# A four-layer graph network in one kernel: own rows of the attention layer weighed on GpSimd, one-hots turned in bf16, and the first convolution of layer 2 scaled behind its product

## The edit

In the first convolution of layer 2 the sums are copied from PSUM as they are, and multiplied by the left matrix alone. The product of the own rows with the right matrix and the bias go to a PSUM tile of their own and are copied to SBUF by ScalarE. VectorE then computes product times inverse degree plus own product, window by window, with the node on the partition, and ScalarE applies the ReLU. The load of the repeated inverse degrees goes. The second convolution is as before.

In layer 3 the product of own rows and self weights moves from VectorE to GpSimd. Windows 0 and 1 of a group still add the own rows by the identity product on TensorE; for windows 2 and 3 VectorE adds them to the PSUM sums, into an SBUF tile that the division then reads. The one-hots are turned from the bf16 complement (1 minus the one-hot) instead of from the 32-bit one-hots, and ScalarE's copy of the turned tile takes 1 minus the value.

```diff
     own, late, full = sb("own", [W, 4, G, D]), sb("late", [W, 4, G, D]), sb("full", [W, 2, G, D])
-    inv, mean_t = sb("inv", [P, 4, GN]), sb("mean_t", [P, 2, GN])
+    inv, mean_t = sb("inv", [P, 4, GN]) if last else None, sb("mean_t", [P, 2, GN])
     own_t = sb("own_t", [P, 2, GN])
...
         joined, kept = sems("inp_made"), sems("inp_kept")
-        mats = ("L2_f_lwT", "L2_f_rwT")
+        own_y, ps_own_y = sb("own_y", [W, 2, G, D]), ps("own_y")
+        own_product, own_kept, mixed = sems("own_product"), sems("own_kept"), sems("mixed")
         bias = 3
...
                 load_group(sp, own, table, own_in, i, c)
+                if not last:
+                    return
                 wait(sp, mean_sb, g - 4 + 1)
                 sp.dma_start(inv[:, c % 4, :], dram["inv_rows"].rearrange("(g n) -> g n", n=GN)[g].partition_broadcast(P)).then_inc(inv_in[c % 4], 16)
-                if last:
-                    wait(sp, resid, g - 4 + 1)
-                    load_group(sp, xs, dram["x2"], x_in, i, c)
-                    load_group(sp, inp, dram["inp"], x_in, i, c)
+                wait(sp, resid, g - 4 + 1)
+                load_group(sp, xs, dram["x2"], x_in, i, c)
+                load_group(sp, inp, dram["inp"], x_in, i, c)
 
...
                     sp.dma_start(group_rows(dram["inp"])[g], inp[:, r, :, :]).then_inc(out[r], 16)
-            steps(sp, [(9 if last else 5, store), (0, load)], 0, z.ng, NRING)
+            steps(sp, [(9 if last else 6, store), (0, load)], 0, z.ng, NRING)
             wait_stores(sp, z, out, 32)
...
                 dve.tensor_tensor(mean_t[:, c % 2, :], ps_sum[c % NS][:, 0:GN], inv[:, c % 4, :], ALU.mult).then_inc(mean_sb, 1)
-            stages = [(2, place), (2, self_edges), (3, mean)]
+
+            def mix(i, c):
+                g, r = group(i, c), c % 4
+                dve.wait_ge(product, g + 1)
+                dve.wait_ge(own_kept, g + 1)
+                wait(dve, stored, g - 4 + 1)
+                for w in range(G):
+                    ins = dve.scalar_tensor_tensor(new[:, r, w, :], ps_y[c % 2][0:W, w * D:(w + 1) * D], t["inv_in"][:, bass.ds(g * G + w, 1)],
+                                                   own_y[:, c % 2, w, :], ALU.mult, ALU.add)
+                ins.then_inc(mixed, 1)
+            stages = [(4, mix), (2, place), (2, self_edges)]
             if last:
...
                 act.wait_ge(turned, g + 1)
-                wait(act, product, g - 2 + 1)
+                wait(act, product if last else own_product, g - 2 + 1)
                 act.activation(own_t[:, c % 2, :], ps_own[:, 0:GN], ACT.Copy).then_inc(turned_sb, 1)
...
             else:
-                def relu(i, c):
+                def keep_products(i, c):
                     g, r = group(i, c), c % 4
...
                     act.activation(inp[:, r, :, :].rearrange("p w f -> p (w f)"), ps_inp[c % 2][0:W, :], ACT.Copy).then_inc(kept, 1)
-                    act.wait_ge(product, g + 1)
-                    act.activation(new[:, r, :, :].rearrange("p w f -> p (w f)"), ps_y[c % 2][0:W, :], ACT.Relu).then_inc(stored, 1)
-                stages = [listing, (4, relu), (3, copy_own)]
+                    act.wait_ge(own_product, g + 1)
+                    wait(act, mixed, g - 2 + 1)
+                    act.activation(own_y[:, c % 2, :, :].rearrange("p w f -> p (w f)"), ps_own_y[0:W, :], ACT.Copy).then_inc(own_kept, 1)
+
+                def copy_sum(i, c):
+                    g = group(i, c)
+                    act.wait_ge(summed, g + 1)
+                    wait(act, product, g - 2 + 1)
+                    act.activation(mean_t[:, c % 2, :], ps_sum[c % 2][:, 0:GN], ACT.Copy).then_inc(mean_sb, 1)
+
+                def relu(i, c):
+                    g, r = group(i, c), c % 4
+                    act.wait_ge(mixed, g + 1)
+                    flat = new[:, r, :, :].rearrange("p w f -> p (w f)")
+                    act.activation(flat, flat, ACT.Relu).then_inc(stored, 1)
+                stages = [listing, (3, copy_own), (3, copy_sum), (5, relu), (4, keep_products)]
             steps(act, stages, 0, z.ng, NRING)
...
                     ins.then_inc(joined, 1)
+                    wait(pe, own_kept, g)
+                    pe.matmul(ps_own_y[0:W, :].rearrange("p (w f) -> p w f", w=G), t["ones"][0:96, 0:W],
+                              t["bias3"][:, bias * D:(bias + 1) * D].unsqueeze(1).to_broadcast([96, G, D]), start=True, stop=False)
+                    for w in range(G):
+                        ins = pe.matmul(ps_own_y[0:W, w * D:(w + 1) * D], own_t[:, c % 2, w * W:(w + 1) * W], wts["L2_f_rwT"][:, :],
+                                        start=False, stop=(w == G - 1))
+                    ins.then_inc(own_product, 1)
+                    pe.wait_ge(mean_sb, g + 1)
+                    wait(pe, mixed, g - 2 + 1)
+                    for w in range(G):
+                        ins = pe.matmul(ps_y[c % 2][0:W, w * D:(w + 1) * D], mean_t[:, c % 2, w * W:(w + 1) * W], wts["L2_f_lwT"][:, :],
+                                        start=True, stop=True)
+                    ins.then_inc(product, 1)
+                    return
                 pe.wait_ge(mean_sb, g + 1)
-                wait(pe, joined if last else stored, g - 2 + 1)
+                wait(pe, joined, g - 2 + 1)
                 parts = [mean_t, own_t]
...
     own_in, x_in, out, state_out = sems("own_in", 4), sems("x_in", 4), sems("out", 4), sems("state_out", 4)
+    pool_step = sems("pool_step")
+    total, totalled = sb("total", [W, 2, HR]), sems("totalled")
     SPREAD = 448
     ps_split = ps_mix[1][0:3 * NJ, SPREAD:512].bitcast(BF16)
+    turned16 = ps_turn[0:W, 0:G * P // 2].bitcast(BF16)
     RDEN, TOP, DST = HF, HF + HEADS, HF + 2 * HEADS
...
                 wait(sp, summed, (g - 4 + 1) * G)
+                wait(sp, totalled, g - 4 + 1)
                 sp.dma_start(own[:, r, :, 0:HF], group_rows(dram["heads"])[g][:, :, 0:HF]).then_inc(own_in[r], 16)
...
                                pattern=[[3, NJ], [0, W]], channel_multiplier=-1).then_inc(picked, 1)
-            rounds(pool, [(10, lambda i, c: norm.power(pool, i, c)), (1, lambda i, c: gather.fetch(pool, i, c))], 0, z.ng, LONG)
+
+            def own_rows(i, c):
+                g, r = group(i, c), c % 4
+                wait_then_step(pool, own_scaled, g + 1, pool_step)
+                wait_then_step(pool, own_in[r], loaded_count(z, i, c, 4), pool_step)
+                pool.tensor_tensor(heads_of(own[:, r, :, 0:HF]), heads_of(own[:, r, :, 0:HF]),
+                                   own[:, r, :, HF:HR].unsqueeze(3).to_broadcast([W, G, HEADS, HID]), ALU.mult).then_inc(owned, 1)
+            rounds(pool, [(10, lambda i, c: norm.power(pool, i, c)), (6, own_rows), (1, lambda i, c: gather.fetch(pool, i, c))], 0, z.ng, LONG)
 
...
                     wait(dve, mixed, (g - 4 + 1) * 2)
-                dve.reciprocal(state[:, r, ws, RDEN:TOP], ps_sum[0:W, :, HF:HR]).then_inc(inverse, 1)
+                sums = ps_sum[0:W, :, 0:HR]
+                if half:
+                    dve.wait_ge(owned, g + 1)
+                    dve.tensor_tensor(total[:, :, :], sums, own[:, r, ws, :], ALU.add).then_inc(totalled, 1)
+                    dve.wait_ge(totalled, g + 1)
+                    sums = total[:, :, :]
+                dve.reciprocal(state[:, r, ws, RDEN:TOP], sums[:, :, HF:HR]).then_inc(inverse, 1)
                 dve.wait_ge(inverse, g * 2 + half + 1)
                 shape = [W, 2, HEADS, HID]
-                dve.tensor_tensor(heads_of(state[:, r, ws, 0:HF]), heads_of(ps_sum[0:W, :, 0:HF]),
+                dve.tensor_tensor(heads_of(state[:, r, ws, 0:HF]), heads_of(sums[:, :, 0:HF]),
                                   state[:, r, ws, RDEN:TOP].unsqueeze(3).to_broadcast(shape), ALU.mult).then_inc(divided, 1)
...
                                   ALU.mult).then_inc(own_scaled, 1)
-                dve.wait_ge(own_scaled, g + 1)
-                dve.wait_ge(own_in[r], loaded_count(z, i, c, 4))
-                dve.tensor_tensor(heads_of(own[:, r, :, 0:HF]), heads_of(own[:, r, :, 0:HF]),
-                                  own[:, r, :, HF:HR].unsqueeze(3).to_broadcast([W, G, HEADS, HID]), ALU.mult).then_inc(owned, 1)
 
...
                 wait(act, spread, g - 4 + 1)
-                act.activation(hot_t[:, c % 4, :, :].rearrange("p w e -> p (w e)"), ps_turn[0:W, :], ACT.Copy).then_inc(turned_sb, 1)
+                act.activation(hot_t[:, c % 4, :, :].rearrange("p w e -> p (w e)"), turned16, ACT.Copy, scale=-1.0, bias=1.0).then_inc(turned_sb, 1)
 
...
                 g = group(i, c)
-                pe.wait_ge(made, g + 1)
+                pe.wait_ge(masked, g + 1)
                 wait(pe, turned_sb, g)
                 for w in range(G):
-                    ins = pe.transpose(ps_turn[0:W, w * P:(w + 1) * P], hot[:, c % LONG, w, :], t["ident"][:, :])
+                    ins = pe.transpose(turned16[:, w * P:(w + 1) * P], not_hot[:, c % 2, w, :], ident16[:, :])
```

(6 more changed lines are left out.)

## The program it belongs to

```python
def _sage_conv(h, src, dst, lw, lb, rw, n_nodes):        # layer 2, called twice
    summed = segment_sum(h[src], dst, n_nodes)
    cnt = segment_sum(ones_like(dst), dst, n_nodes)
    agg = summed / maximum(cnt, 1.0)[:, None]
    return agg @ lw.T + lb + h @ rw.T
inp = x @ fc_w.T + fc_b
h = relu(_sage_conv(x, src, dst, f_lw, f_lb, f_rw, n_nodes))     # the first convolution
h = _sage_conv(h, src, dst, n_lw, n_lb, n_rw, n_nodes)
out = relu(h + inp)

# layer 3, 4 heads of 64
h = (x @ W).reshape(n, HEADS, HID)
e = leaky_relu(a_src[src] + a_dst[dst], 0.2)
ex = exp(e - segment_max(e, dst)[dst])
alpha = ex / segment_sum(ex, dst)[dst]
agg = segment_sum(h[src] * alpha[:, :, None], dst)
out = relu(agg + bias) @ fc_w + fc_b
```

## The kernel as it stood

| | value |
|---|---|
| median of 3 runs | 6403.51 us (6400.61 to 6405.34) |
| profiled execution | 6406.66 us, span 6404.9 us |
| mean granted TensorE clock | 0.931 of full speed |
| PE busy | 5367.1 us (84%) |
| DVE busy | 4992.1 us (78%) |
| POOL busy | 4343.0 us (68%) |
| ACT busy | 3670.5 us (57%) |
| first convolution of layer 2, 3650 to 4150 us: PE, DVE, ACT, POOL busy | 437.81, 204.47, 170.40, 353.76 of 500 us |
| layer 3, 5150 to 6250 us: PE, DVE, ACT, POOL busy | 1061.52, 983.07, 608.48, 601.39 of 1100 us |
| DMA share in these two stretches | 0.92 and 0.61 |

### Profiler output for the unedited kernel

One profiled execution on the slowest core, in us unless ns is written; L12 is line 12 of the kernel. 1 busy time (PEld: TensorE's weight loads), 2 busy tenths in 40 slices (PEclk: granted clock), 3 DMA queues, 4 the chain that ended last, 5 costly groups with the idle time before them and its releaser, 6 DMA issues. The chain is left out here.

```text
span 6404.9 us, 142660 instructions
## 1 busy us (share of the span) xinstructions
PE 5367.1 (84%) x33411; PEld 3975.8 (62%) x33411; DVE 4992.1 (78%) x18734; ACT 3670.5 (57%) x10376; POOL 4343.0 (68%) x4092
## 2 busy tenths in 40 slices
PE   4888778359999588888888688869998899999995
PEld 1433333146666376666666588867887677777774
DVE  9998888379999488888888344447887698988895
ACT  4765666237666377777777233336666455555553
POOL 2777777758888478788887477757877455555552
PEclk9999989679999799999999799989999899999997
DMA  5400000059889699999998599979999565655662
GB/s 196 161 1 1 1 1 1 1 158 274 271 271 273 173 237 240 244 246 241 241 242 224 156 260 261 260 203 319 326 325 312 154 179 160 170 163 163 171 169 85
DMA packets 701303, 1206.54 MB, mean 188 GB/s; under 512 B 125814, under 2 KB 358614, under 8 KB 701040
## 3 DMA queue, kind: packets, MB, share of 16 engines
q1 hardware_dynamic: 563536, 934.51, 49.8%
q0 software_dynamic: 137504, 269.36, 16.8%
HBM read 784.62 MB, written 418.94 MB: 188 GB/s over the span
## 5 line engine op out<-in xcount | busy, mean ns | idle before, releaser
L983 POOL TENSOR_TENSOR l_rstd<-l_rstd,pow 112x4 f32<-112x4 f32 x336 | 411.6, 1225 | 543.5 <-DVE l_rstd L978 538.6
L994 ACT ACTIVATE l_new<-l_res,l_shift,l_rstd 112x128 f32<-112x128 f32 x1344 | 553.0, 487 | 261.2 <-DVE l_shift L988 258.7
L1017 POOL DMA_INDIRECT l_rows_in<-heads_rows,l_idx_in x448 | 557.0, 1243 | 130.9 <-issue 125.5
L616 POOL DMA_INDIRECT edges_dst<-carry_r,idx x448 | 441.7, 986 | 245.7 <-issue 244.5
L503 DVE CUSTOM_DVE_ANT_0 junk<-hotw,ps_rank 128x448 f32<-128x448 bf16 x896 | 518.6, 611 | 85.5 <-issue 45.0
L1017 POOL DMA_INDIRECT l_rows_in<-in_x,l_idx_in x448 | 495.1, 1105 | 130.1 <-issue 124.0
L1017 POOL DMA_INDIRECT l_rows_out<-other_rows,l_idx_out x448 | 484.2, 1081 | 136.6 <-issue 127.7
L1017 POOL DMA_INDIRECT l2a_rows_in<-x_rows,l2a_idx_in x448 | 431.5, 963 | 179.5 <-issue 147.0
L1017 POOL DMA_INDIRECT l2b_rows_in<-h_rows,l2b_idx_in x448 | 456.7, 1019 | 132.0 <-issue 126.3
L1017 POOL DMA_INDIRECT l_rows_in<-own_rows,l_idx_in x448 | 457.0, 1020 | 128.9 <-issue 112.3
L616 POOL DMA_INDIRECT edges_src<-carry_r,idx x448 | 441.4, 985 | 136.5 <-issue 136.5
(11 more groups left out here) (456 smaller groups left out, 17241.9 us busy)
## 6 DMA issues: line engine op xcount, KB each, us to landing
state_rows<-l_state SPq DMA_DIRECT2D x112, 469.0 KB, 4.5
heads_rows<-l2b_heads SPq DMA_DIRECT2D x112, 455.0 KB
l_late<-late_dst SPq DMA_DIRECT2D x224, 224.0 KB
x_rows<-l_new SPq DMA_DIRECT2D x224, 224.0 KB
own_rows<-l_tab SPq DMA_DIRECT2D x112, 448.0 KB
other_rows<-l_tab SPq DMA_DIRECT2D x112, 448.0 KB
l_other<-other_rows SPq DMA_DIRECT2D x112, 448.0 KB
l_own<-own_rows SPq DMA_DIRECT2D x112, 448.0 KB
```

The costliest lines, as they stand in the source:

```text
L616: pool.indirect_dma_start(dram["edges"][k], bass.IndirectOffsetOnAxis(ap=idx[:, r, k:k + 1], axis=0), carry[:, r, k, :], None, bounds_chec ...
L983: pool.tensor_tensor(self.rstd[:, b, :], self.rstd[:, b, :], self.t["pow"][0:W, 0:G], ALU.pow).then_inc(self.rstd_ready, 1)
L994: ins = act.activation(out[:, w, :], r[:, w, :], ACT.Identity, scale=self.rstd[:, b, w:w + 1], bias=self.shift[:, b, w:w + 1])
L1017: pool.indirect_dma_start(self.rows[:, r, w, :], None, self.table, bass.IndirectOffsetOnAxis(ap=self.idx[:, r, w:w + 1], axis=0)).then_inc ...
```

## On the chip

New time over old: 1.0449, so slower.

The kernel takes 6692.48 us (median of 4 runs, 6684.19 to 6697.46) against 6402.46 us before: ratio 1.0449, interval 1.0433 to 1.0466. It is 290 us slower, where 55 us faster was forecast.

A forecast was written before the change was run, and what follows sets the result against it. VectorE was taken to set layer 3's pace, with TensorE nearly as full: 6403.5 us minus 60 for layer 3, plus 5 for slipping rounds, zero for layer 2's first convolution, gave about 6348 us, range 6318 to 6398.

The forecast's parts named there:

- where the prediction counted zero: Layer 2's first convolution: TensorE work and its only stop stay, scaling moves to engines with room; effect counted as zero.
- TensorE's one wait stays: Layer 2's first convolution: TensorE's only stop, the copy of the turned own rows, 62.7 us in 500 us, stays.
- onto engines with room: Layer 2's first convolution: the scaling moves behind the product, onto engines with room; counted in the zero.
- Less DMA traffic: Layer 2's first convolution: less DMA traffic buys nothing, since TensorE never waits for a DMA; counted in the zero.
- Layer 3 was to gain 60 us: Layer 3: VectorE sets the pace and loses net 0.54 us a group, 60 us over 112 groups.
- the product of 1.23 us: Layer 3: the product of the own rows leaves VectorE, 1.23 us a group.
- the addition priced at 0.69 us: Layer 3: VectorE gains an addition over 520 elements from PSUM, priced like the division over 512, 0.69 us.
- 5 us for rounds that slip: Layer 3: GpSimd's new round fits narrowly in a closed chain, so some rounds slip; 5 us given back.
- TensorE doesn't become the limit: Layer 3: fewer identity products and 16-bit turns relieve TensorE by more than VectorE loses.
- the strongest way to the other side: Layer 3: GpSimd's product takes 4.5 us or more, its round 11.9 us, kernel near 6460 us; slower overall 0.10.
- an estimate of 2.45: Layer 3: GpSimd's product of the own rows estimated at twice VectorE's 1.23 us, making GpSimd's round 9.9 us.

## Review

### Why the prediction was wrong

The main cause lies where the prediction counted zero. It said that layer 2's first convolution keeps its TensorE work, that TensorE's one wait stays, and that the scaling moves "onto engines with room". The work and that wait did stay, and the engines had room: ScalarE was busy for 170 of 500 us. What failed is the step from room to no cost. Each engine of this kernel works off its list in order, and the change put ScalarE's two stages that wait for the end of TensorE's round (the copies of the turned own rows and of the sums) in front of the copy of the own product, which had long been ready and for which VectorE and TensorE waited. In the trace ScalarE stood idle for 5.0 us a round ahead of those two stages. A ring of turn, five stages of ScalarE, scaling, one-hots, self edges and sum came to 7.5 us a group against 5.4. It cost 234 of the 290 us. With nothing changed but the order of ScalarE's stages the kernel took 6454 us instead of 6692 us, and the convolution 601 us against 604 us before the change; with VectorE's order changed instead the kernel took 6564 us, from a shorter ring of 6.4 us. The 51 us by which 6454 us is above the kernel before lie in layer 3. The trace of before had durations for nearly everything in the ring; I never wrote down who waits for whom in the new order.

Less DMA traffic was said to buy nothing. That held: with ScalarE's order mended the DMA share of the convolution is 0.75 instead of 0.92 at the same 5.4 us a group.

Layer 3 was to gain 60 us, 0.54 us a group, and lost 63. The terms that were read from rows held: the product of 1.23 us left VectorE, and the addition priced at 0.69 us took 0.70 us. Missing was a term. The prediction saw GpSimd and VectorE in each other's way, but gave 5 us for rounds that slip and looked for the contention in GpSimd's round. It is on VectorE, the full engine: the copy of 16 elements that comes while GpSimd's product runs is held until its end. Of 112 copies 94 started during the product, and 93 of these ended within 0.08 us after it. The copy took 772 ns in the mean instead of 212 ns; with the copy moved away the next instruction, a maximum of two SBUF tiles, took 648 ns instead of 173 ns. With GpSimd's product cut to a quarter the copy was back at 207 ns and VectorE's usual round (the median from one group to the next) at 10.82 us, against 11.37 us with the whole product and 10.96 us in the kernel before. So the hold-up costs 0.55 us of a usual round, which is shown. Of the 63 us, the usual rounds account for about 45 (0.4 us times 112) and long rounds for some 11.

The Trainium skill, page "SBUF — State Buffer", section "Who interferes with whom", says that VectorE contends with GpSimd when it copies in a two-port mode, where the one that issued second fully blocks, and when an instruction has two SBUF inputs while GpSimd reads SBUF. The trace agrees for the maximum of two SBUF tiles, and for the copy in that it ended with the product; that the copy runs in a two-port mode no run here shows.

The hold-up is not the whole loss. Without it the usual round is only 0.14 us shorter than in the kernel before, not 0.54 us. With ScalarE's order in layer 2 mended, the kernel took 6442 us with the quarter of the product and 6454 us with the whole, a difference that is not clear of noise. "TensorE doesn't become the limit" was a sum of busy times and missed the way through TensorE and ScalarE. TensorE's turns are copied by ScalarE, behind ReLU and layer norm, before it can start the ranking of the next group, the product over which VectorE takes the maxima; with about 1 us less to do it stood waiting for that copy, up to 1.0 us a round and 48.6 us in 1200 us, a wait that does not exist in the kernel before. With the identity products put back on TensorE that wait fell from 49.2 us to nothing, and the kernel became slower by only 0.4%, so the relief of TensorE had been worth no more than that.

TensorE's granted clock over 1100 us of layer 3 fell from 0.98 to 0.91: the half-clock level, 1.2 GHz, was granted for 51 us in 10 stretches before and 195 us in 39 after. The loop body is eight rounds long, and the round across its end takes some 6 us more in either kernel. Of the other 71 rounds of the loop 5 are more than 0.6 us longer than usual in the kernel after, 12 us together, and 1 in the kernel before. All 5 overlap such a stretch, but so do 27 rounds of usual length. Putting TensorE's work back left 26 stretches. With the work put back and GpSimd's product cut to a quarter, TensorE was as busy as in the kernel before (1058 and 1062 of 1100 us) and waited as rarely for VectorE's maxima (10 and 9 times), and the half clock still came in 33 stretches. So idle time of TensorE alone does not explain the lower clock; its cause, and what it costs, stay open.

GpSimd's round, named as the strongest way to the other side, was not it: its product took 1.90 us against an estimate of 2.45, its gathers became faster, 982 instead of 1259 ns, and it stood idle for 373 of 1200 us waiting for VectorE.

### What to carry to other kernels

Before adding stages to engines that work in order, write for each stage what it waits for and when that is ready in the round; a stage that waits for the round's last event goes behind all that are ready earlier. Idle time on an engine is room only if its list reaches the new work in time. When elementwise work moves from VectorE to GpSimd, look at what VectorE would start with operands in SBUF while that work runs: here a product of 1.90 us on GpSimd held up such a copy, or such a maximum, until its end and cost VectorE 0.55 us a round.

### What the runs showed of the hardware

A multiplication of 112 x 1024 32-bit elements took 1902 ns on GpSimd and 1225 ns on VectorE, 1.55 times as long; a quarter of it took 0.62 us on GpSimd. GpSimd is slowed beside VectorE too: its gather instructions had a mean of 1259 ns in the kernel before and 982 ns once the product of own rows had left VectorE, and the gather under way during that product was recorded with 1.92 us, against 0.95 us for the one before it and the one after it. In every run VectorE's reductions from PSUM had a mean of 682 to 686 ns, and its divisions and additions that read PSUM one of 691 to 700 ns, with GpSimd's product beside them or without it.
